# A decoder layer on one core: expert weights loaded in another place, x laid out by batch, bias rows padded to 128

## What was changed

The order of the list FF is new, and every load and every split has its own step (FF_LOADS, FF_SPLITS) and, where its memory is still in use, its own two counts to wait for (FF_FREE). A load is issued between p_out and p_in of its step; before, it was issued behind p_in, q_out and q_in. x_hi, x_lo, x2_hi and x2_lo are laid out as batch, k, token instead of k, batch-and-token; w2 has another order inside the memory of x. The bias tile, the tile that picks its rows and what they are made from have 128 partitions instead of 4, with zeros behind the fourth, cleared by Pool. In the expert stage the choice of half 1 is spread, saved and used one slot later.

```diff
-        x_hi = sb("x_hi", [P, KT, T], F32R)
-        x_lo = sb("x_lo", [P, KT, T], F32R)
+        x_hi = sb("x_hi", [P, B, KT, P], F32R)
+        x_lo = sb("x_lo", [P, B, KT, P], F32R)
...
-        FF = [(0, e, k) for k in range(2) for e in range(E)] + [(0, 0, 3)]
-        EARLY = len(FF)
-        FF += [(0, e, 2) for e in range(E)] + [(0, 1, 3)]
-        FF += [(1, e, k) for k in range(2) for e in range(E)] + [(0, 2, 3)]
+        FF = [(0, 0, 0), (0, 1, 0), (0, 2, 0), (0, 0, 1), (0, 1, 1), (1, 0, 0), (1, 1, 0), (0, 2, 1), (1, 2, 0), (0, 0, 3)]
+        FF += [(1, e, 1) for e in range(E)] + [(0, e, 2) for e in range(E)] + [(0, 1, 3), (0, 2, 3)]
         FF += [(1, e, k) for k in range(2, KT) for e in range(E)]
-        FF_EARLY = {24: (0, 24), 32: (1, 24), 40: (2, 32), 48: (3, 48), 53: (4, 48), 56: (5, 56), 57: (6, 56)}
+        FF_LOADS = {24: (0,), 32: (1,), 40: (2,), 48: (3,), 53: (4,), 54: (5,), 55: (6,), 56: (7,), 57: (8,), 58: (9,),
+                    59: (10, 11), 60: (12, 13), 61: (14, 15), 62: (16,), 63: (17, 18)}
+        FF_SPLITS = {25: (0,), 33: (1,), 41: (2,), 49: (3,), 54: (4,), 55: (5,), 56: (6,), 57: (7,), 59: (8,),
+                     60: (9, 10), 61: (11, 12), 62: (13, 14), 63: (15, 16)}
+        FF_FREE = {0: (24, 0), 1: (24, 0), 2: (32, 0), 3: (48, 0), 4: (48, 0), 5: (0, 58), 6: (0, 59), 7: (56, 0),
+                   8: (0, 60), 9: (56, 56), 10: (0, 61), 11: (0, 62), 12: (0, 63), 13: (0, 64), 16: (60, 64), 17: (64, 64)}
...
                 p_out(i)
+                for n in FF_LOADS.get(i, ()):
+                    load_ff(n, n + 1)
...
                     q_in(i + 3)
-                if i in FF_EARLY:
-                    n, steps = FF_EARLY[i]
-                    sp.wait_ge(s.s_done, steps)
-                    if n == EARLY - 1:
-                        sp.wait_ge(s.q_done, NT - B)
-                    load_ff(n, n + 1)
                 if i == NT - 4:
-                    sp.wait_ge(s.q_done, NT)
-                    sp.wait_ge(s.s_done, NT - 4)
-                    load_ff(EARLY, EARLY + 4)
-                    sp.wait_ge(s.wo_lo_done, 4 * G)
+                    sp.wait_ge(s.bias_cleared, 1)
...
-            sp.wait_ge(s.s_done, NT)
-            load_ff(EARLY + 10, EARLY + 13)
             sp.wait_ge(s.o_done, NT - B)
-            load_ff(EARLY + 13, len(FF))
+            load_ff(19, len(FF))
...
-                if i - 1 in FF_EARLY:
-                    split_ff(FF_EARLY[i - 1][0], FF_EARLY[i - 1][0] + 1)
+                if i == NT - 5:
+                    pool.memset(bias_raw[:], 0.0).then_inc(s.bias_cleared, 1)
+                for n in FF_SPLITS.get(i, ()):
+                    split_ff(n, n + 1)
                 if last and j >= 3:
-                    if j >= 4:
-                        split_ff(2 * j - 1, 2 * j + 1)
                     ln_rsqrt(3 + j - 3, j - 3)
-            split_ff(15, 16)
+            split_ff(17, 18)
...
-                    pe.matmul(bank_, x_hi[:, k, tok], hi, start=(k == 0), stop=False)
+                    pe.matmul(bank_, x_hi[:, b, k, :], hi, start=(k == 0), stop=False)
...
-                pe.matmul(out_ap, pick_b[0][0:4, :], bias[0:4, c], start=True, stop=False)
+                pe.matmul(out_ap, pick_b[0][:], bias[:, c], start=True, stop=False)
...
-                pe.matmul(out_ap, pick_b[1][0:4, :], bias[0:4, c], start=True, stop=False)
+                pe.matmul(out_ap, pick_b[1][:], bias[:, c], start=True, stop=False)
...
-                if n == 3:
+                if n == 4:
                     spread_choice(1)
```

More of the change, by code:

```diff
@@ L139, in __init__ @@
         self.pattern = sem("pattern")
+        self.bias_cleared = sem("bias_cleared")
         self.bias_dma = sem("bias_dma")
@@ L307, in build @@
         W1_ORDER = (3, 4, 5, 6, 0, 1, 2, 7)
+        W2_ORDER = (0, 3, 1, 4, 2, 5, 6, 7)
         w_hi, w_lo, w_raw = {}, {}, {}
-        for w, where, order in ((0, "wq_hi_a", W1_ORDER), (1, "x_hi", tuple(range(2 * KT)))):
+        for w, where, order in ((0, "wq_hi_a", W1_ORDER), (1, "x_hi", W2_ORDER)):
             for k in range(KT):
@@ L313, in build @@
                 w_raw[w, k] = over(f"w{w}_raw{k}", where, [P, E * D], F32, 4 * E * D * order[2 * k + 1])
-        x2_hi = over("x2_hi", "v_all", [P, KT, T], F32R)
-        x2_lo = sb("x2_lo", [P, KT, T], F32R)
+        x2_hi = over("x2_hi", "v_all", [P, B, KT, P], F32R)
+        x2_lo = sb("x2_lo", [P, B, KT, P], F32R)
         bias = over("bias", "raw", [P, E * D], F32R)
@@ L457, in load_ff @@
                     w, e, k = FF[n]
+                    scored, projected = FF_FREE.get(n, (0, 0))
+                    after(sp, s.s_done, scored)
+                    after(sp, s.q_done, projected)
                     sp.dma_start(w_raw[w, k][:, bass.ts(e, D)], (w1, w2)[w][e, k * P:(k + 1) * P, :]).then_inc(s.ff_dma[n], 16)
@@ L697, in _ @@
                     split_v(g + 1, 0)
-                if i - 1 in FF_EARLY:
-                    split_ff(FF_EARLY[i - 1][0], FF_EARLY[i - 1][0] + 1)
+                if i == NT - 5:
+                    pool.memset(bias_raw[:], 0.0).then_inc(s.bias_cleared, 1)
+                for n in FF_SPLITS.get(i, ()):
+                    split_ff(n, n + 1)
                 if last and j >= 3:
-                    if j >= 4:
-                        split_ff(2 * j - 1, 2 * j + 1)
                     ln_rsqrt(3 + j - 3, j - 3)
-            split_ff(15, 16)
+            split_ff(17, 18)
             ln_rsqrt(8, 5)
-            split_ff(16, 17)
+            split_ff(18, 19)
             ln_rsqrt(9, 6)
-            split_ff(17, 18)
+            split_ff(19, 20)
             ln_rsqrt(10, 7)
-            split_ff(18, len(FF))
+            split_ff(20, len(FF))
             for b in range(B):
@@ L758, in save_hi @@
                 act.wait_ge(s.x_turned, B * n + b + 1)
-                copy(hi[:, :, bass.ts(b, P)], pb[bank_][:].rearrange("p (k t) -> p k t", k=KT)).then_inc(s.x_hi_done, 1)
+                copy(hi[:, b], pb[bank_][:].rearrange("p (k t) -> p k t", k=KT)).then_inc(s.x_hi_done, 1)
             split_kv(0, 4)
@@ L918, in _ @@
                     gate_exp(1)
-                if n == 4:
+                if n == 5:
                     save_choice(1)
@@ L1052, in save_lo @@
                 dve.wait_ge(s.x_hi_done, B * n + b + 1)
-                cols_ = bass.ts(b, P)
-                rest(lo[:, :, cols_], pb[bank_][:].rearrange("p (k t) -> p k t", k=KT), hi[:, :, cols_]).then_inc(s.x_lo_done, 1)
+                rest(lo[:, b], pb[bank_][:].rearrange("p (k t) -> p k t", k=KT), hi[:, b]).then_inc(s.x_lo_done, 1)
             norm_keys(B - 1)
@@ L1084, in block_q @@
                               in_=q_n[:].rearrange("p (h j c) -> p h j c", h=R, j=NB)).then_inc(s.q_blocked, 1)
-            dve.tensor_reduce(owns[0:4, 0, :], ident[0:4, 0:4].rearrange("p (e i) -> p e i", i=2), AX, ALU.add)
-            link(dve.tensor_reduce(owns[0:4, 1, :], ident[0:4, 0:4].rearrange("p (e i) -> p i e", i=2), AX, ALU.add))
-            dve.tensor_tensor(sign[0:4, :], owns[0:4, 1, 0:1], owns[0:4, 1, 1:2], ALU.subtract)
+            dve.tensor_reduce(owns[:, 0, :], ident[:, 0:4].rearrange("p (e i) -> p e i", i=2), AX, ALU.add)
+            link(dve.tensor_reduce(owns[:, 1, :], ident[:, 0:4].rearrange("p (e i) -> p i e", i=2), AX, ALU.add))
+            dve.tensor_tensor(sign[:], owns[:, 1, 0:1], owns[:, 1, 1:2], ALU.subtract)
             save_lo(0, 0, x_hi, x_lo, X_BANKS[0])
@@ L1183, in split_bias @@
                     after(dve, s.bias_done, e)
-                    dve.tensor_scalar(bias_hi[0:4, :].bitcast(F32R), bias_raw[0:4, c], sign[0:4, 0:1], None,
+                    dve.tensor_scalar(bias_hi[:].bitcast(F32R), bias_raw[:, c], sign[:, 0:1], None,
                                       ALU.mult).then_inc(s.bias_hi_done, 1)
                     dve.wait_ge(s.bias_hi_done, e + 1)
-                    dve.scalar_tensor_tensor(out=bias[0:4, c], in0=bias_raw[0:4, c], scalar=owns[0:4, 1, 1:2],
-                                             in1=bias_hi[0:4, :], op0=ALU.mult, op1=ALU.add).then_inc(s.bias_done, 1)
+                    dve.scalar_tensor_tensor(out=bias[:, c], in0=bias_raw[:, c], scalar=owns[:, 1, 1:2],
+                                             in1=bias_hi[:], op0=ALU.mult, op1=ALU.add).then_inc(s.bias_done, 1)
             def pick_rows():
                 for w in range(2):
-                    ins = dve.tensor_tensor(pick_b[w][0:4, :], owns[0:4, 0, w:w + 1].to_broadcast([4, P]),
-                                            ones[0:4, :].to_broadcast([4, P]), ALU.mult)
+                    ins = dve.tensor_tensor(pick_b[w][:], owns[:, 0, w:w + 1].to_broadcast([P, P]),
+                                            ones[:].to_broadcast([P, P]), ALU.mult)
                 ins.then_inc(s.bias_done, 1)
@@ L1330, in _ @@
                     top_values(1)
-                if n == 5:
+                if n == 6:
                     coefficients(1)
@@ L1468, in queries @@
```

(21 more changed lines are left out.)

## The program it belongs to

```python
x = _layernorm(x + _L0_attn_ref(x))                  # self attention over the batch, 8 x 8 for each position
x = _layernorm(x + _L0_xattn_ref(x, ctx, mask, ...))  # 32 query heads of 128, 8 key/value heads, RMS norm of q and k
x = _layernorm(x + _L0_ffn_ref(x, ...))               # 3 experts, the best 2 of each batch pair, picked by its first token
# expert e: act_e(x @ w1[e] + b1[e]) @ w2[e] + b2[e], act = tanh, gelu, silu; w1, w2: 3 x 512 x 512
# router input: h and the ratio of mean |h| over two parts of the sequence
```

## Baseline

| | before |
|---|---|
| median of 3 runs | 783.75 us (783.26 to 784.04) |
| the profiled execution's own time | 789.43 us |
| its span in the trace | 787.7 us |
| TensorE matmul busy | 713.1 us, 91% |
| VectorE busy | 522.1 us, 66% |
| ScalarE busy | 419.8 us, 53% |
| Pool busy | 354.2 us, 45% |
| granted TensorE clock, mean | 0.973 of full speed |
| mean DMA rate | 135 GB/s |

### Its profile

One profiled execution on the slowest core, in us unless ns is written; L12 is line 12 of the kernel. 1 busy time (PEld: TensorE's weight loads), 2 busy tenths in 40 slices (PEclk: granted clock), 3 DMA queues, 4 the chain that ended last, 5 costly groups with the idle time before them and its releaser, 6 DMA issues.

```text
span 787.7 us, 12243 instructions
## 1 busy us (share of the span) xinstructions
PE 713.1 (91%) x3396; PEld 581.9 (74%) x3396; DVE 522.1 (66%) x1006; ACT 419.8 (53%) x1682; POOL 354.2 (45%) x341
## 2 busy tenths in 40 slices
PE   6999999899999999899899999998964658989996
PEld 5888778788888888788688788787753546757774
DVE  6786534487788877687678687686674795344444
ACT  4464234576677776577567567675552523422221
POOL 5452511774565564664565565565255627000000
PEclk9999999999999999999999999999996889989999
DMA  9632102466566565466456566565443430000001
GB/s 291 221 130 81 41 19 69 129 205 194 174 201 199 165 203 181 139 197 200 155 182 204 159 190 192 160 190 163 140 137 118 141 101 1 1 14 14 27 14 41
DMA packets 115195, 105.99 MB, mean 135 GB/s; under 512 B 13236, under 2 KB 81332, under 8 KB 115128
## 3 DMA queue, kind: packets, MB, share of 16 engines
q1 hardware_dynamic: 115128, 105.20, 42.7%
HBM read 69.50 MB, written 35.65 MB: 133 GB/s over the span
## 4 chain that ended last, share of the span: by engine, by line
PE 43%; SPq 14%; DMA 12%; DVE 11%; POOL 10%; issue 8%; ACT 2%; POOLq 0%; DVEq 0%; ACTq 0%
DMA p_dram<-p_b 7%; SPq L436 7%; SPq L452 5%; PE bank L1512 3%; DMA w_raw<-w 3%; PE bank L1514 3%; PE bank L1513 3%; PE bank L1475 3%; PE bank L1477 3%; PE bank L1476 3%; PE bank L1362 2%; PE bank L1364 2%; PE bank L1363 2%; PE bank L1490 2%; PE bank L1352 2%
## 5 line engine op out<-in xcount | busy, mean ns | idle before, releaser
L805 ACT ACTIVATE sx<-sx,neg_max 128x128 f32<-128x128 f32 x256 | 100.5, 394 | 100.9 <-DVE neg_max L1108 100.9
L1512 PE MATMUL bank<-wo_hi,at_hi 128*128 128x512 f32 x256 | 110.1, 430 | 45.3 <-DVE at_lo L928 45.3
L553 POOL TENSOR_TENSOR q_rstd<-q_ms,neghalf 128x4 f32<-128x4 f32 x64 | 64.5, 1008 | 156.6 <-DVE q_ms L1067 156.3
L1513 PE MATMUL bank<-wo_lo,at_hi 128*128 128x512 f32 x256 | 104.1, 407 | 0.0
L1514 PE MATMUL bank<-wo_hi,at_lo 128*128 128x512 f32 x256 | 104.0, 406 | 0.0
L813 ACT ACTIVATE sx<-sx,rsum 128x128 f32<-128x128 f32 x256 | 81.8, 393 | 34.0 <-DVE rsum L1112 34.0
L1512 PEld LDWEIGHTS bank<-wo_hi,at_hi 128*128 128x128 f32 x256 | 50.6, 198 | 57.1 <-DVE at_lo L928 48.0
L1076 DVE TENSOR_TENSOR q_n<-bank,q_rstd 128x512 f32<-128x512 f32 x64 | 44.3, 692 | 70.2 <-POOL q_rstd L553 70.2
L798 ACT ACTIVATE junk<-bank 128x128 f32<-128x128 f32 x256 | 66.5, 273 | 16.0 <-PE bank L1477 15.8
L553 POOL TENSOR_TENSOR rstd<-ve,neghalf 128x1 f32<-128x1 f32 (+1 forms) x18 | 10.7, 595 | 140.6 <-DVE ve L1043 135.0
L928 DVE TENSOR_TENSOR pt_lo<-pt,pt_hi 128x512 fp32r<-128x512 f32 x64 | 56.1, 877 | 23.6 <-ACT pt_hi L719 23.3
(11 more groups left out here) (200 smaller groups left out, 1788.1 us busy)
## 6 DMA issues: line engine op xcount, KB each, us to landing
q_dram<-q_b SPq DMA_DIRECT2D x64, 256.0 KB, 2.2
q_t<-q_dram SPq DMA_DIRECT2D x256, 64.0 KB, 2.1
p_dram<-p_b SPq DMA_DIRECT2D x64, 256.0 KB, 2.2
pt<-p_dram SPq DMA_DIRECT2D x256, 64.0 KB, 2.0
raw<-wq_t SPq DMA_DIRECT2D x32, 256.0 KB, 3.1
raw<-wo_t SPq DMA_DIRECT2D x32, 256.0 KB, 3.3
w_raw<-w SPq DMA_DIRECT2D x24, 256.0 KB, 3.2
cols<-x_cols SPq DMA_DIRECT2D x8, 256.0 KB, 3.2
```

The costliest lines, as they stand in the source:

```text
L553: return pool.tensor_tensor(dst, src, neghalf[:, 0:n], ALU.pow)
L805: ins = act.activation(sx[:, h, :], sx[:, h, :], ACT.Exp, bias=neg_max[:, h:h + 1], accum_out=esum[:, h:h + 1])
L1512: pe.matmul(pb[4][:], at_hi[:, h, :], hi, start=(h == 0), stop=False)
L1513: pe.matmul(pb[4][:], at_hi[:, h, :], lo, start=False, stop=False)
```

## Timing with the edit

The edit saved 5.5% of the run time.

The changed kernel takes 739.8 us (median of 4 runs, 738.95 to 743.74), the kernel before 783.89 us beside it: a ratio of 0.9445, 95% interval 0.9409 to 0.9481, so 44 us faster. The profiled execution after took 738.95 us with a span of 737.2 us.

The account below looks back on a forecast made before the run. It took TensorE as the bound, pausing until the queries run out only where the attention chain through VectorE is late. Gains of 15, 8, 2.5 and about 9 us sum to 34.5, less some 2: 751 us, between 742 and 764.

Parts of the forecast that it names:

- the 15: Attention steps, 260 to 600 us: earlier expert-weight loads take back 15 of the 21.3 us TensorE waits for at_lo.
- The long pause: VectorE's 8.8 us wait at L1048 for a root behind two late splits should go too: 8 us.
- The bias: Expert stage: on 128 rows, bias matmul and the one behind start after 0.23 us; 0.3 us each, 32 matmuls, about 9 us.
- The later choice: Expert stage, second half: choosing later moves matmul L1578 off its 3.1 us wait, giving 2.5 us.
- The 2 us taken off: Deduction of some 2 us for reads of the probabilities queued behind loads and for new waits of Pool.
- The way to a slower kernel: Loads delay probabilities about 1 us in 15 steps, Pool's earlier splits hold up roots, bias no shorter: 790 us; slower chance 0.03.
- Clearing the bias tile: Clearing on Pool for the 128-row bias was estimated to cost 2 us, off the path.

## Review

### Why the prediction was right in direction and too small

**The main cause.** The kernel went from 783.9 to 739.8 us, 44 us where some 33 were forecast, in the main because the expert weights now land before Pool comes to split them. Before, Pool, which works in order, stood in front of a weight while the root that VectorE needed next stood behind it, and TensorE stood in front of VectorE. In the traces this gives 25.8 us by step 60 and 8.4 us in step 61, some 34 of the 50.5 us between the two profiled executions (the medians differ by 44). With only the seven early loads moved into the gap between the store and the reads of the probabilities, the kernel before went from 787.9 to 763.6 us. With no load moved and Pool's work put in another order, it went to 762.0 us, which shows that it is Pool's wait and not the traffic. With the loads put back behind the reads in the changed kernel, it took 773.3 us, where the kernel before took 789.9.

**The step that failed** is the size of one term: of the 21.3 us that TensorE waited for the attention chain, in eight places, the prediction took back 15. The mechanism was the forecast one, but about 26 us came back. Two things were wrong with the 15. First, it was set below the waits without a reason, and almost all of them went: up to the scores of step 61 TensorE's idle time fell from 21.3 to 1.3 us. Second, a wait was priced at its idle time alone. The same 1541 matmuls were 315.7 us busy before and 308.3 after, 7.4 us on top of the 20.0 of idle time. An estimated 5 of these are the clock: behind three of the eight pauses it fell to its lower level for a while, and the matmuls started 0.43 us apart instead of 0.23. That makes 27.4 us by the scores of step 61, of which the last 1.6 are counted above with that step. The trace of before has the rows for this: the granted clock of the stretch, 0.98, and the spacing of the matmuls behind a pause.

**The long pause**, in which VectorE waited 8.8 us at step 61 for a root behind two late splits, was forecast to give back 8 us and gave 8.4. In the changed kernel it hangs on the earlier loads of the two weights that Pool splits in step 60, which, by the code, the new layout and order allow: with these two loaded late again, VectorE waited 8.9 us for the root and the span grew by 7.6 us. The loads in the gap alone had left the pause as it was. The new layout was not the only way to it: with Pool doing the root ahead of the splits, in the kernel before, the wait fell to 0.9 us.

**The bias**, on 128 rows instead of four, was forecast at about 9 us, from 0.3 us for each of 32 matmuls. With it alone the kernel before went from 787.9 to 775.9 us, and its trace gains 9.7 us from slot 0 to slot 15. That the sum came out is in part luck. A slot that TensorE bounds gained 0.8 us for its two bias matmuls and not 0.6, since the bias matmul's own start also came later, 0.32 us behind the matmul ahead instead of 0.23, which the prediction left out; and the first three slots gained only 0.3 us together, where it counted all 16. The Trainium skill says under "TensorEngine Tiling (Array Packing)", Key Properties, that a change of tiling mode drains TensorE. That fits a loss on both sides of a four-row matmul that vanishes with 128 rows, but no run here shows a change of mode or varied the rows in between.

**The later choice** (the choice for batches 4 to 7 used one slot later) was forecast at 2.5 us and is worth 2.4 by the traces with the choice put back; the times alone don't settle it.

**The 2 us taken off** for reads that queue behind loads and for new waits of Pool were not there to see: between 260 and 600 us Pool waits 2.9 us in all for weights after the change, where it waited 49.4. The way to a slower kernel, reads delayed by 1 us in each of 15 steps, did not come about: with the early loads in the gap alone TensorE had no pause from 260 to 540 us. Its 790 us do not follow from those steps either, which would be 15 us on top of 784. Clearing the bias tile, put at 2 us of Pool, took 1.39 us. One term was not in the sum: 2.8 us came between the first bias matmuls of slots 2 and 3, where TensorE had waited 1.7 us for Pool's last split and now finds it done. The bias alone gives 0.3 us there, so 2.5 are left; they came too with the loads put back behind the reads, and so belong to the spread splits and the new layout and order.

Read from the traces, the terms are 25.8, 8.4, 9.7, 2.4 and 2.5 us, 48.8 of the 50.5 us between them. The trace of before was of an execution 5.5 us above its median, and where those 5.5 us lie is not known; so each size holds for these executions, and the sum with 26 in place of 15, some 43 us net against 44 measured, fits better than it can be known.

### What to carry to other kernels

A wait at the head of an in-order engine is charged to everything behind it: look not at who needs the late data, but at what stands behind the wait, and either start the transfer sooner or put the work that others need in front of it. Price a pause of TensorE by its idle time and by the slower matmuls that can follow it, which the windows view shows when two stretches with the same number of matmuls are laid side by side. Where a matmul of few rows stands between full ones, read the starts of its neighbours, ahead and behind, before calling it cheap.

### What the hardware showed

- Two matmuls on four rows cost a slot 0.8 us more than two on 128 rows of the same width, though four rows of 128 carry almost none of the work. Around the second of them the starts lie 0.32 us (to it), 0.42 (to the next) and 0.34 (to the one after) apart, where 128 rows give 0.23 each.
- Of eight pauses of TensorE in a dense stretch, three were followed by slow matmuls: those before 390.49 us (3.59 us), 450.33 us (1.91 us) and 590.41 us (2.88 us), the last two only after the first few matmuls had run at full speed. A pause of 3.01 us (before 330.05 us) was followed by a stretch whose granted clock reads 1.00. So what comes behind a pause does not go by its length.
- Loads of 256 KB issued right behind the store of the probabilities did not delay the steps: with the loads of steps 24 to 56 there, TensorE was busy for 280.00 of 280 us (260 to 540 us) while the transfers ran at 192 GB/s, before at 180.
